# A step's two halves: a slot's channel mix behind its node mix, a slot's hand-overs in each half

### Which function is being tuned?

```python
def _L0_conv_ref(x, W_w, W_b, ...):          # B, C, N, T = 8, 128, 512, 64
    xw = einsum('bcnt,dc->bdnt', x, W_w) + W_b
    x_in = transpose(xw, (0, 3, 2, 1))
    h = x_in.sum(axis=1)
    e = h @ a1 + transpose(h @ a2)
    adj_w = e * cw
    adj1 = softmax(relu(einsum('btnc,mc->bnm', x_in, memory) * scale))
    adj2 = softmax(relu(einsum('bnc,bmc->bnm', h, h) * scale))
    adj_w = softmax(adj_w + (stack([adj1, adj2], -1) @ fc_w[0] + fc_b[0]) * cwa)
    adj = adj_w * mask_of_top_k(adj_w, k=409)
    xh = einsum('bcnt,bnm->bcmt', xw, adj)          # node mix
    xh = einsum('bcnt,cd->bdnt', xh, theta)         # channel mix
    out = einsum('bcnt,dc->bdnt', xh, conv_w) + conv_b
    return out * emb + x
```

### What does the change do?

On PE a step goes from node mix 0, node mix 1, channel mixes 0 and 1 to node mix 0, channel mix 0, node mix 1, channel mix 1. On ACT and DVE a slot's hand-overs are taken apart: slot 1's stand at the head of an iteration, slot 0's between the two half steps of side work, one iteration earlier in the program than before. All instructions and buffers stay as they were.

```diff
--- before.py
+++ after.py
@@ -352,16 +352,14 @@
                     last = nc.tensor.matmul(ps_adj[:, 1, :], pb_split[:, 1, :], hi, start=False, stop=i == NT - 1)
                 last.then_inc(bias_done, 1)
 
-            def channel_mix(g):
-                for s in range(2):
-                    pe.wait_ge(yl_ready, 2 * g + s + 1)
-                    if g >= 1:
-                        pe.wait_ge(scaled_ready, 2 * (g - 1) + s + 1)
-                    o = ps_out[:, s, :]
-                    nc.tensor.matmul(o, p_split[:, 0, :], y_hi[:, g % YB, s, :], start=True, stop=False)
-                    nc.tensor.matmul(o, p_split[:, 1, :], y_hi[:, g % YB, s, :], start=False, stop=False)
-                    last = nc.tensor.matmul(o, p_split[:, 0, :], y_lo[:, g % YB, s, :], start=False, stop=True)
-                    last.then_inc(mix_done, 1)
+            def channel_mix(g, s):
+                pe.wait_ge(yl_ready, 2 * g + s + 1)
+                if g >= 1:
+                    pe.wait_ge(scaled_ready, 2 * (g - 1) + s + 1)
+                o = ps_out[:, s, :]
+                nc.tensor.matmul(o, p_split[:, 0, :], y_hi[:, g % YB, s, :], start=True, stop=False)
+                nc.tensor.matmul(o, p_split[:, 1, :], y_hi[:, g % YB, s, :], start=False, stop=False)
+                nc.tensor.matmul(o, p_split[:, 0, :], y_lo[:, g % YB, s, :], start=False, stop=True).then_inc(mix_done, 1)
 
             for u in range(PROJECT_H, UNITS):
                 side(-2, u)
@@ -371,12 +369,15 @@
                 b, u = g // PAIRS, 2 * (g % PAIRS)
                 if g < STEPS:
                     node(g, 0)
+                if g >= 2:
+                    channel_mix(g - 2, 0)
+                if g < STEPS:
                     side(b, u)
                     node(g, 1)
                     if u == 0:
                         sum_bias(b)
                 if g >= 2:
-                    channel_mix(g - 2)
+                    channel_mix(g - 2, 1)
                 if g < STEPS:
                     side(b, u + 1)
 
@@ -478,12 +479,11 @@
                     act.wait_ge(row_done, 2 * (g - XN + 1))
                 nc.scalar.copy(x_nat[:, g % XN, :, :], bias_e[:, (g // PAIRS) % 2, None, :].to_broadcast([P, 2, N])).then_inc(xb_set, 1)
 
-            def split_y(g):
-                for s in range(2):
-                    act.wait_ge(node_done, 2 * g + s + 1)
-                    if g >= YB:
-                        act.wait_ge(mix_done, 2 * (g - YB) + s + 1)
-                    nc.scalar.copy(y_hi[:, g % YB, s, :], ps_y[g % YP][:, s, :]).then_inc(yh_ready, 1)
+            def split_y(g, s):
+                act.wait_ge(node_done, 2 * g + s + 1)
+                if g >= YB:
+                    act.wait_ge(mix_done, 2 * (g - YB) + s + 1)
+                nc.scalar.copy(y_hi[:, g % YB, s, :], ps_y[g % YP][:, s, :]).then_inc(yh_ready, 1)
 
             for u in range(PROJECT_H, UNITS):
                 side(-2, u)
@@ -494,11 +494,12 @@
             for g in range(STEPS + 1):
                 b, u = g // PAIRS, 2 * (g % PAIRS)
                 if g >= 1:
-                    split_y(g - 1)
+                    split_y(g - 1, 1)
                     set_bias(g - 1)
                 if g < STEPS:
                     side(b, u)
                     split_x(g + 2)
+                    split_y(g, 0)
                     side(b, u + 1)
 
         @block.gpsimd
@@ -672,17 +673,15 @@
                 if r < B and u == project_wh_at(r) + 1:
                     take_wh1(r)
 
-            def split_y(g):
-                for s in range(2):
-                    dve.wait_ge(yh_ready, 2 * g + s + 1)
-                    V.tensor_tensor(y_lo[:, g % YB, s, :], ps_y[g % YP][:, s, :], y_hi[:, g % YB, s, :], ALU.subtract).then_inc(yl_ready, 1)
-
-            def scale_out(g):
+            def split_y(g, s):
+                dve.wait_ge(yh_ready, 2 * g + s + 1)
+                V.tensor_tensor(y_lo[:, g % YB, s, :], ps_y[g % YP][:, s, :], y_hi[:, g % YB, s, :], ALU.subtract).then_inc(yl_ready, 1)
+
+            def scale_out(g, s):
                 if g >= OB:
                     dve.wait_ge(stored[g % OB], 16 * (g // OB))
-                for s in range(2):
-                    dve.wait_ge(mix_done, 2 * g + s + 1)
-                    V.tensor_tensor(o_sb[:, g % OB, s, :], ps_out[:, s, :], emb_sb[:, :], ALU.mult).then_inc(scaled_ready, 1)
+                dve.wait_ge(mix_done, 2 * g + s + 1)
+                V.tensor_tensor(o_sb[:, g % OB, s, :], ps_out[:, s, :], emb_sb[:, :], ALU.mult).then_inc(scaled_ready, 1)
 
             for j in range(CHUNKS):
                 add_time(0, j)
@@ -700,13 +699,17 @@
             for g in range(STEPS + 3):
                 b, u = g // PAIRS, 2 * (g % PAIRS)
                 if g >= 3:
-                    scale_out(g - 3)
+                    scale_out(g - 3, 1)
                 if 1 <= g <= STEPS:
-                    split_y(g - 1)
+                    split_y(g - 1, 1)
                 if g < STEPS and u == 2:
                     make_bias(b)
                 if g < STEPS:
                     side(b, u)
+                if 2 <= g < STEPS + 2:
+                    scale_out(g - 2, 0)
+                if g < STEPS:
+                    split_y(g, 0)
                     side(b, u + 1)
 
 
```

### Where does the old version spend its time?

The page is one execution under the profiler, slowest core; times in us unless marked ns, Lnnn a source line. Parts: engine busy times, 40 slices in busy tenths (PEclk is TensorE's granted clock), DMA queues, the critical chain, the costliest instruction groups (busy, mean ns, idle before and its releaser), DMA issues.

```text
span 2039.1 us, 25479 instructions
## 1 busy us (share of the span) xinstructions
PE 1911.1 (94%) x8196; PEld 1544.1 (76%) x8196; DVE 1722.2 (84%) x2939; ACT 959.4 (47%) x1376; POOL 1561.3 (77%) x1316
## 2 busy tenths in 40 slices
PE   0949989999999999999999999999999999999997
PEld 0427867887788877887788877888778888888886
DVE  7796999999979999899989999799989787643333
ACT  0315544645455454545445554544546454444442
POOL 0105877888788888887888878888888888888886
PEclk9979999999999999999999999999999999999999
DMA  9847989799998999999998999999998889989996
GB/s 357 303 159 221 306 268 265 205 314 291 317 270 230 332 296 320 227 281 305 313 288 218 325 288 324 245 253 329 300 263 202 230 221 234 232 218 235 231 232 174
DMA packets 150082, 541.45 MB, mean 266 GB/s; under 512 B 17088, under 2 KB 17600, under 8 KB 149952
## 3 DMA queue, kind: packets, MB, share of 16 engines
q1 hardware_dynamic: 113088, 405.59, 57.3%
q0 software_dynamic: 36864, 134.23, 34.5%
HBM read 405.54 MB, written 134.22 MB: 265 GB/s over the span
## 4 chain that ended last, share of the span: by engine, by line
PE 57%; DVE 37%; issue 3%; DMA 2%; POOL 0%; ACT 0%; POOLq 0%; SPq 0%; DVEq 0%; ACTq 0%
PE ps_y L337 14%; PE ps_y L338 14%; PE ps_y L339 14%; DVE low L621 6%; DVE o_sb L685 6%; DVE y_lo L678 5%; DVE xs L568 5%; DVE rest L630 5%; PE ps_out L361 4%; PE ps_out L363 4%; PE ps_out L362 4%; DVE work L600 3%; DVE adj_lo L638 2%; DMA stage<-x_time_dram 2%; DVE prob L634 1%
## 5 line engine op out<-in xcount | busy, mean ns | idle before, releaser
L530 POOL TENSOR_TENSOR o_sb<-o_sb,x_nat 128x512 f32<-128x512 f32 x512 | 660.9, 1327 | 294.1 <-DVE o_sb L685 217.4
L337 PE MATMUL ps_y<-adj_hi,xt_hi 128*128 128x512 f32 x2048 | 804.6, 393 | 26.9 <-DVE adj_lo L638 26.9
L338 PE MATMUL ps_y<-adj_lo,xt_hi 128*128 128x512 f32 x2048 | 800.1, 391 | 0.0
L339 PE MATMUL ps_y<-adj_hi,xt_lo 128*128 128x512 f32 x2048 | 799.8, 391 | 0.0
L520 POOL TENSOR_TENSOR xt_lo<-xt_in,xt_hi 128x512 fp32r<-128x512 f32 x512 | 680.8, 1367 | 75.5 <-ACT xt_hi L473 75.5
L685 DVE TENSOR_TENSOR o_sb<-ps_out,emb_sb 128x512 f32<-128x512 f32 x512 | 330.6, 687 | 267.0 <-PE ps_out L363 266.8
L486 ACT CAST y_hi<-ps_y 128x512 fp32r<-128x512 f32 x512 | 292.5, 584 | 479.0 <-PE ps_y L339 478.6
L337 PEld LDWEIGHTS ps_y<-adj_hi,xt_hi 128*128 128x128 f32 x2048 | 387.1, 189 | 112.3 <-DVE adj_lo L638 30.2
L338 PEld LDWEIGHTS ps_y<-adj_lo,xt_hi 128*128 128x128 f32 x2048 | 386.9, 189 | 81.6 <-issue 1.4
L339 PEld LDWEIGHTS ps_y<-adj_hi,xt_lo 128*128 128x128 f32 x2048 | 386.3, 189 | 81.0
L678 DVE TENSOR_TENSOR y_lo<-ps_y,y_hi 128x512 fp32r<-128x512 f32 x512 | 328.0, 683 | 7.6 <-ACT y_hi L486 7.6
(11 more groups left out here) (89 smaller groups left out, 1116.8 us busy)
## 6 DMA issues: line engine op xcount, KB each, us to landing
xt_in<-xt_dram SPq DMA_DIRECT2D x256, 512.0 KB, 4.7
x_nat<-x_dram POOLq DMA_DIRECT2D x256, 512.0 KB, 7.9
out_dram<-o_sb SPq DMA_DIRECT2D x256, 512.0 KB, 5.1
stage<-x_time_dram SPq DMA_DIRECT2D x224, 512.0 KB, 8.2
stage<-x_dram SPq DMA_DIRECT2D x32, 512.0 KB, 4.4
cw_sb<-cw_dram SPq DMA_DIRECT2D x1, 1024.0 KB, 8.1
cwa_sb<-cwa_dram SPq DMA_DIRECT2D x1, 1024.0 KB, 10.3
memT_sb<-mem_t_dram SPq DMA_DIRECT2D x1, 256.0 KB, 5.6
```

Source lines behind the costliest of these rows:

```text
L337: nc.tensor.matmul(o, xt_hi[:, g % XS, s, i, :], hi, start=i == 0, stop=False)
L338: nc.tensor.matmul(o, xt_hi[:, g % XS, s, i, :], lo, start=False, stop=False)
L339: last = nc.tensor.matmul(o, xt_lo[:, g % XS, s, i, :], hi, start=False, stop=i == NT - 1)
L530: nc.gpsimd.tensor_tensor(o_sb[:, g % OB, s, :], o_sb[:, g % OB, s, :], x_nat[:, g % XN, s, :], ALU.add).then_inc(row_done, 1)
```

### What were the times without the change?

| what | value |
|---|---|
| time, median of 3 (lowest, highest) | 2040.93 us (2040.88, 2043.72) |
| the profiled execution: time, span | 2040.88 us, 2039.1 us |
| PE busy | 1911.1 us, 94% of the span, 8196 matmuls |
| DVE busy | 1722.2 us, 84% |
| POOL busy | 1561.3 us, 77% |
| ACT busy | 959.4 us, 47% |
| chain that ended last | PE 57%, DVE 37%, issue 3%, DMA 2% |

### Did it help?

Slower: a run takes 1.1% more time than it did.

The changed kernel takes 2062.73 us (median of 6; 2057.29 to 2067.98), the kernel before 2040.72 us in the same comparison. The ratio is 1.0111, 95% interval 1.0091 to 1.0130: slower by 22 us. 2043 us was predicted, and 2030 to 2054 as the range; the time lies outside it.

What follows compares the result with a forecast made beforehand. The prediction took PE to bound the kernel, with DVE close behind. From 2041 us it added 3 for checking twice and took off 1 at the end: 2043 us, 8 times in 10 between 2030 and 2054.

Steps and rivals of the forecast that it cites:

- The end: After the last step, POOL starts its last skip additions half a step earlier, worth at most one addition of 1.3 us.
- the price of checking twice: In the loop, DVE's lateness is checked twice a step: 0 to 1 us at some 15 crowded places, about 3 us.
- one kind of wait, 33.9 us: Channel mixes waiting for DVE to scale the same slot of the step before: 20 waits, all the loop can win, 1.7%.
- The equal room: At ps_out, a slot is free for scaling 6.1 us in both orders, so DVE may be late by about 5.5 us.
- The other side: In most crowded places shorter side-work runs keep DVE within its limit, half of 33.9 us goes: 2024 us; faster by over 0.2%: 0.25.

### Why was the prediction wrong?

- **The main cause.** The new order makes PE wait for DVE in the middle of a step, and makes the second half step's side work wait for slot 0's hand-overs (its scaling and its split). Where the adjacency's heavy pieces stand unevenly in a step, this cost PE 12.4 us more at the edges between batches and 7.0 us more in steps 16 to 20 of the batches. Moving two tiles' mask and adj_lo (the low part of an adjacency tile) to the other half of the same steps, with no change of what a step has to do, brought the changed kernel from 2062.7 to 2039.0 us; in the kernel before the same moves took 4.4 us off. So 19 of the 22 us hung on which half the pieces stood in. How much of that is the order and how much is that POOL stretched the pieces is shown only in part (below).

- **What held.** PE bounds the kernel, no work was added, and PE's losses in the loop are waits for DVE and the half clock behind some of them. The end was also read rightly: the last step starts 23.6 us later, the span is 22.8 us longer, so the end is 0.8 us shorter (an addition of 1.3 us at most was forecast).

- **The step that failed: the price of checking twice.** The prediction named a mechanism, that a heavy first half makes DVE's lateness peak in mid-step, and priced it at 0 to 1 us for each of 15 places. That is 0 to 15 us; the 3 us that went into the sum was a choice at its low end. PE's loss in the loop grew by 22.0 us: 12.4 at the batches' edges, which the prediction put at nothing, 7.0 in steps 16 to 20, where the lateness does peak in mid-step, and 2.6 elsewhere. In steps 16 to 20 of batch 4, PE's wait went from 1.56 to 3.14 us: search, adj_lo and a sum over time all stood ahead of slot 0's scaling, a single sum behind it, and the adj_lo had become 1.28 us longer. Both count. At the schedule as it was, the waits at step 18 grew by 4.8 us over batches 1 to 5 and this adj_lo by 4.2 us. With DVE's pieces held at fixed lengths and POOL's cut short, the new order still took 13.0 us more than the old (2070.2 against 2057.2 us), all of it in steps 16 to 20 (PE lost 44.8 us there instead of 29.3).

- **What was missed: a batch's edge.** The prediction looked at the channel mixes' buffer, ps_out, alone. But the next batch's first node mix waits for the last adj_lo, which stood in a second half step. Before, DVE could do it right behind the one ahead of it. After, slot 0's scaling and split come first: at the start of batch 5 PE stopped for 1.59 us more, and over all batches' edges it lost 12.4 us more (18.1 instead of 5.7). Putting this one piece into the first half step took 8.7 us off the changed kernel (2054.0 us).

- **What was missed: the loss before.** The prediction took one kind of wait, 33.9 us, for all that PE lost in the loop. Added up from the start of one matmul to the next, and without the first batch's start, PE lost 55.8 us: about 40 at matmuls that waited for DVE, about 10 at half clock, the rest in small pieces. This widens what a change could win and doesn't explain the loss.

- **What was missed: pieces that POOL stretches.** The prediction took side work as fixed in length. An adj_lo takes 0.68 us alone, but 6.22 us at the end of batch 4 (5.0 before) and 2.83 us ahead of the wait at batch 4's step 18 (1.55 before): it ran beside POOL's additions and subtractions, and met them at another moment than before. The Trainium skill, page "SBUF — State Buffer", section "Who interferes with whom", says that a DVE instruction with two inputs in SBUF contends with a GpSimd instruction that reads SBUF. The trace agrees: with POOL's instructions cut to 16 columns the mean fell from 2.17 to 0.71 us. It is the place of a stretched piece that counts, and not the sum. In sum over the five kinds of pieces that it touches, DVE spent 237.7 us before and 241.4 us after; with PE's new order alone it was 218.1 us, and that kernel still took 2060.8 us. But ahead of slot 0's scaling a longer adj_lo was a longer wait: at step 18 of the changed kernel PE waited 0.71 us where it took 0.74 us, and 2.9 to 3.1 us where it took 2.8. And at the batch's edge, where the last adj_lo is wanted next, nothing was lost without stretching (2.1 us in the new order, 1.8 in the old).

- **The equal room.** That DVE may be late by 5.5 us in both orders was worked out, and no run measured it. That the place of a hand-over must move together with PE's order does show: with PE's order alone, and so slot 0's scaling wanted 2.7 us earlier, the kernel took 20.4 us more than before. What the whole change gained on that kernel in steps 11 to 15 (24.3 us lost instead of 39.9, nearly all of it at half clock) it lost at the two places above.

- **The other side.** 2024 us was to come if shorter runs of side work kept DVE within its limit. The runs between hand-overs did get shorter, and PE's waits for scaling rose from 20 to 31: DVE has the same pieces to do in a step, and each half step's limit now has to be met by itself. Even with the two tiles' pieces moved, the new order was 2.9 us slower than the old with the same moves (2039.0 against 2036.0 us), so no run shows a gain from it.

How the 22 us divide between order and stretching stays open: fixed lengths also moved all pieces against each other, and moving the two masks lowered the stretched pieces' sum (from 241.4 to 225.6 us) along with the waits. What the runs do show is that the edge's 12.4 us needed both, that most of what the waits at step 18 grew by went along with a longer adj_lo, and that at equal lengths the order alone still costs time in steps 16 to 20.

### What carries over to other kernels?

Splitting a hand-over in two doesn't give the slower engine more room when each buffer's release and reuse stay as far apart as they were: it replaces one limit a step by two, and each half's work must then fit by itself. Before splitting, lay the side work out by half steps, and first look at what the next stage waits for, since work behind the new hand-over starts later. If the split stays, the heavy pieces have to be spread over the halves; here two numbers in a schedule were worth 23.7 us to the split kernel, and it then stood where the unsplit one had been. And look at how long each piece really takes at its place: a piece that runs beside another engine can change its length when the order shifts it.

### What did the runs show of the hardware?

DVE's adj_lo didn't wait for one POOL instruction but for four that followed each other: it took 6.22 us and ended 0.6 us after the last of them, while POOL issued a DMA, and POOL's instructions took 1.6 us meanwhile instead of 1.3.

A wait of PE of 3.14 us was followed by matmuls at half clock, 1.2 instead of 2.4 GHz: the granted clock of the kernel after (stretch, length, busy us with instructions of PE, PEld, DVE, ACT, POOL, then the clock, the DMA share and GB/s) was

```profile
1255.00:1260.40 5.40, 5.40 (x26) 4.45 (x24) 5.40 (x10) 3.12 (x5) 5.40 (x6) 1.00 1.01 300
...
1264.50:1266.60 2.10, 2.10 (x6) 1.63 (x5) 2.10 (x3) 0.00 (x0) 1.27 (x2) 0.50 1.10 353
```

There the matmuls start 0.43 us apart instead of 0.23. Not every such wait was followed by it: behind one of 2.94 us, in batch 5, the clock stayed whole:

```profile
1503.81 0.47 PE L360 MATMUL ps_out<-y_hi,p_split 128*128 128x512 f32 x1 [2.94 <-DVE o_sb L684]
...
1504.30:1508.00 3.70, 3.70 (x18) 3.02 (x18) 3.70 (x7) 0.49 (x2) 3.22 (x3) 1.00 1.06 318
```

Half clock isn't the cause of the slowdown, for matmuls at half clock lost as much before (14.4 us) as after (13.8 us). But it can add to the price of a wait: with PE's order alone such matmuls lost 24.3 us, 9.9 us more than before and so about half of that kernel's 20.4 us, and with both masks moved only 4.9 us. So 8.9 of the 23.7 us that moving both masks brought the changed kernel lie there; of the 4.4 us in the kernel before, 2.1 do (14.4 to 12.3).
